# A two-layer decoder: a token load moved ahead of a store, and token sums on tiles of 32x64

**Trace summary.** One profiled execution on the slowest core, in us unless ns is written; L12 is line 12 of the kernel. 1 busy time (PEld: TensorE's weight loads), 2 busy tenths in 40 slices (PEclk: granted clock), 3 DMA queues, 4 the chain that ended last, 5 costly groups with the idle time before them and its releaser, 6 DMA issues. The chain is left out here.

```text
span 1608.4 us, 72839 instructions
## 1 busy us (share of the span) xinstructions
PE 1545.9 (96%) x28420; PEld 1316.6 (82%) x28420; DVE 1224.0 (76%) x3513; ACT 915.4 (57%) x2620; POOL 676.8 (42%) x1068
## 2 busy tenths in 40 slices
PE   7999999999999999999999999999999999999795
PEld 5887788787778888888788787799999999999664
DVE  6889888677777777777777776578888888888664
ACT  5777777643545545554554554566666666666251
POOL 3666656511333333333333333234444444444345
PEclk9999999999999999999999999999999999999998
DMA  3214312111131100111110011121212212122231
GB/s 102 72 46 114 80 54 57 48 54 46 51 73 31 29 26 26 28 27 28 31 29 26 26 30 29 42 60 48 64 48 59 62 44 64 48 59 60 82 114 35
DMA packets 157669, 82.55 MB, mean 51 GB/s; under 512 B 17641, under 2 KB 153115, under 8 KB 157568
## 3 DMA queue, kind: packets, MB, share of 16 engines
q1 hardware_dynamic: 154800, 77.68, 18.0%
q0 software_dynamic: 2048, 3.15, 0.6%
q10 hardware_dynamic: 720, 0.33, 0.1%
HBM read 61.03 MB, written 21.27 MB: 51 GB/s over the span
## 5 line engine op out<-in xcount | busy, mean ns | idle before, releaser
L1493 PE MATMUL bank<-diff_xT,diff_w_score 128*32 128x128 f32 x8192 | 249.1, 273 | 1.7 <-DVE diff_z L1723 0.9
L1493 PEld LDWEIGHTS bank<-diff_xT,diff_w_score 128*32 128x32 f32 x8192 | 219.2, 110 | 25.0 <-issue 19.2
L1618 ACT ACTIVATE diff_keys<-bank 128x512 f32<-128x512 f32 x256 | 152.3, 595 | 148.6 <-PE bank L1493 148.4
L2097 ACT ACTIVATE lat_prob<-bank,lat_neg_max 128x128 f32<-128x128 f32 x512 | 181.1, 367 | 94.5 <-DVE lat_neg_max L2252 93.7
L1808 POOL TENSOR_TENSOR diff_prob<-diff_prob,diff_inv_sum 128x512 f32<-128x512 f32 x64 | 67.0, 1047 | 337.9 <-DVE diff_inv_sum L1711 337.9
L2314 POOL TENSOR_TENSOR lat_prob<-lat_prob,lat_inv_sum 128x512 f32<-128x512 f32 x128 | 133.4, 1042 | 146.3 <-DVE lat_inv_sum L2234 145.4
L2020 PE MATMUL bank<-lat_catT,lat_query 128*128 128x128 f32 x1024 | 139.2, 279 | 2.3 <-ACT lat_query L2108 2.1
L1988 PE MATMUL bank<-lat_catT,lat_w_score 128*128 128x128 f32 x1024 | 137.9, 278 | 3.1 <-issue 2.5
L2008 PE MATMUL bank<-lat_w_vo,lat_ctxT 128*128 128x128 f32 x1024 | 130.3, 275 | 1.1 <-ACT lat_ctxT L2120 1.1
L1988 PEld LDWEIGHTS bank<-lat_catT,lat_w_score 128*128 128x128 f32 x1024 | 124.4, 192 | 4.8 <-issue 3.8
L2020 PEld LDWEIGHTS bank<-lat_catT,lat_query 128*128 128x128 f32 x1024 | 124.4, 192 | 4.7 <-ACT lat_query L2108 3.7
(11 more groups left out here) (274 smaller groups left out, 3688.4 us busy)
## 6 DMA issues: line engine op xcount, KB each, us to landing
lat_c_rep<-cat SPq DMA_DIRECT2D x128, 128.0 KB
stage<-low_y SPq DMA_DIRECT2D x64, 64.0 KB, 1.6
diff_x_rep<-stage SPq DMA_DIRECT2D x128, 32.0 KB, 1.7
lat_c_t<-cat SPq DMA_DIRECT2D x32, 128.0 KB, 2.2
exp_w<-in_L_ffn_w_dram SPq DMA_DIRECT2D x16, 256.0 KB, 3.0
expert_rows<-latw_zeros SPq DMA_DIRECT2D x4, 548.0 KB, 6.5
exp_rows<-expert_rows SPq DMA_DIRECT2D x8, 274.0 KB, 3.6
low_x_t<-in_x_dram SPq DMA_DIRECT2D x32, 64.0 KB, 1.9
```

The lines of the kernel that those rows point to most:

```text
L1493: last = nc.tensor.matmul(ring[(k + d) % 2][at, j * P:(j + 1) * P], w_score[:, H1 * (k // 2) + HS * d + 4 * (k % 2) + j, at], xT[:, :], st ...
L1618: nc.scalar.activation(keys[:, k // 2, 4 * (k % 2):4 * (k % 2) + 4, :].rearrange("p h t -> p (h t)"), ring[(k + d) % 2][:, :], ACT.Copy).t ...
L2097: last = nc.scalar.activation(prob[:, q, m, :], ps_s[q][:, m * T:(m + 1) * T], ACT.Exp, bias=neg_max[:, q, m:m + 1], accum_out=row_sum[:, ...
```

**Starting point.**

| what | value |
|---|---|
| median of 3 runs | 1613.26 us (1611.52 to 1615.08) |
| profiled execution: time, span | 1610.17 us, 1608.4 us |
| mean granted TensorE clock | 0.992 |
| TensorE busy, whole span | 1545.9 us (96%) |
| window 342 to 405 us (most of the feed-forward stage, start of the next): TensorE, VectorE busy | 56.73, 45.48 of 63 us |
| window 700 to 1000 us (differential stage): TensorE, VectorE, ScalarE busy | 298.13, 223.32, 155.85 of 300 us |

**Reference program.**

```python
x = _norm(x + L0_attn(x))              # 16 heads of 8
x = _norm(x + L0_xattn(x, ctx))        # 16 heads of 8, causal
x = _norm(x + L0_ffn(x))               # relu(h)**2 between 128 -> 512 -> 128; h has a low-rank part
x = _norm(x + L1_attn(x))              # differential attention: two sets of 16 heads of 64
x = _norm(x + L1_xattn(ctx, x))        # latent attention, 16 heads of 64
x = _norm(x + L1_ffn(x))               # 8 experts

# L1_attn
a1 = softmax(where(causal, q1 @ k1.T / 8, -1e30)); a2 = softmax(where(causal, q2 @ k2.T / 8, -1e30))
o = (a1 @ v1 - lam * (a2 @ v2)) * (1 - 0.8)
return o @ Wo
```

**Change tried.** In the feed-forward stage each slot issues the load of group g+3 instead of g+2, still ahead of its store of group g-2, also in slot -1, which issued none before. The load of a group waits for the same sum as before. In `mixes` each product is cut into two, one for each half (64) of the 128 output partitions of a bank, so that it has 64 columns of weights and not 128; moving data and outputs are the same.

```diff
         def slot(g, k, m, on):
-            if on(2) and not (isinstance(g, int) and g < 0):
-                self.load(sp, g + 2, (m + 2) % 4)
+            if on(3):
+                self.load(sp, g + 3, (m + 3) % 4)
             if on(-2):
 
                 wait(sp, self.y_done, g - 1)
@@
                 for q in range(4):
                     at = slice(L * q, L * (q + 1))
-                    nc.tensor.matmul(ps_mix[q][:, :], x_rep[at, 0, :], probT[at, d, 0:2 * LO], start=True, stop=False)
+                    for half in (slice(0, D // 2), slice(D // 2, D)):
+                        nc.tensor.matmul(ps_mix[q][half, :], x_rep[at, 0, half], probT[at, d, 0:2 * LO], start=True,
+                                         stop=False)
                 for q in range(4):
                     at = slice(L * q, L * (q + 1))
-                    last = nc.tensor.matmul(ps_mix[q][:, LO:2 * LO], x_rep[at, 1, :], probT[at, d, 2 * LO:WIDE],
-                                            start=False, stop=True)
+                    for half in (slice(0, D // 2), slice(D // 2, D)):
+                        last = nc.tensor.matmul(ps_mix[q][half, LO:2 * LO], x_rep[at, 1, half], probT[at, d, 2 * LO:WIDE],
+                                                start=False, stop=True)
                 last.then_inc(mix_done, 1)
```

**Forecast.** TensorE was taken to set the pace of both touched stages. From 1613.3 us, 4.3 was subtracted for the feed-forward load and 0.5 added for the tiles, giving 1609.5 us, range 1604 to 1617.

**Effect.** The kernel needs nearly the same time, 0.4% less.

| what | before | after |
|---|---|---|
| median, 5 runs each | 1612.86 us | 1606.42 us (1605.3 to 1607.12) |
| profiled execution: time, span | 1610.17, 1608.4 us | 1606.42, 1604.7 us |
| mean granted TensorE clock | 0.992 | 0.989 |

The ratio is 0.996 with a 95% interval of 0.9945 to 0.9974, so the kernel is 4.2 to 8.9 us faster; the medians differ by 6.4 us.

What follows compares the result with a forecast made beforehand.

Steps and rivals of the forecast that it cites:

- the reason given for the load: Feed-forward: the token load stands behind a store in SyncE's queue that waits for normalized rows, but needs only the token sum.
- the load would go out early enough: Feed-forward: put ahead of the store, the load goes out some 2.2 us earlier, which covers more than TensorE's 0.96 us wait.
- the feed-forward term: Feed-forward: nearly all of TensorE's 4.7 us idle before the token transposes comes back, 4.3 us less in the sum.
- eight narrow tiles would run side by side: Differential sums: eight 32x64 tiles run side by side, as seen in the head scores, so nothing is gained in streaming.
- the tile term: Differential sums: added instructions against narrower weight loads, between -3 and +5 us over 64 half pairs, centre +0.5 us.
- The bound of 0.08: Differential sums: twice the instructions may cost up to 0.08 us per half pair, from 0.69 - 0.61.
- The feared other side: Differential sums: doubled instructions issue too slowly, 0.15 us per half pair, 9.6 us in all, 1618.6 us; slower: chance 0.16.

Runs made afterwards that it cites:

- run 64: Not a follow-up run: the words come from "The sums run 64 times", the differential sums running once for each half of the heads of a pair.

**Why the prediction was right, and which terms were off.**

The prediction was 1609.5 us (1604 to 1617), against 1606.42 measured, and it gave a change to the faster side by over 0.2% a chance of 0.50. The direction was right, and so was the reason given for the load. The sizes were not: 3.8 us of gain were forecast and 6.4 came (4.2 to 8.9 by the interval). Both terms of the sum were off to the same side, so nothing cancelled: the load brought more than forecast, and the narrower tiles, counted as a small cost, were a small gain.

**The main cause.** The measured gain is that the feed-forward token load no longer stands in SyncE's program behind a store that waits for normalized rows. With this move alone, and the old tiles, the kernel took 1607.61 us against 1613.28, which is 5.7 of the 6.4 us; with the tiles alone it took 1612.51. In the trace of the whole change the feed-forward stage, counted from its third token transpose, fell from 73.62 to 67.79 us, the load went out 0.74 us after the start of the sum it needs, not 2.72 us, and TensorE's idle time for that transfer fell from 3.9 us to none. The Trainium skill, page "DMA: Bandwidth & Descriptors", section "Anatomy of one DMA — SWDGE (gpsimd) path", states in its account of transfers issued by GpSimd that any semaphore wait happens on the issuing sequencer before dispatch, not in the DMA engines. By that, a wait in front of a store holds every later transfer of the same program, and the trace before agrees for the transfers of SyncE: the store went out at 346.83 and the load 0.73 us later, at 347.56, though the sum that the load itself needs was done at 345.26.

**That the load would go out early enough.** Forecast: about 2.2 us sooner after the sum. Measured: 2.0 us sooner (2.72 - 0.74), enough to cover the whole wait. With the load ahead of the store but waiting for the same normalized rows, the stage from the same mark took 71.00 us, against 67.79 with the whole change and 73.62 before. So the wait for those rows and the turn behind the store both mattered, at 3.2 and 2.6 us.

**The size of the feed-forward term.** This is where the sum was furthest off. It had "4 us less, perhaps 5" (4.3), taken from TensorE's recorded idle time in front of the token transposes (4.7 us, 3.9 of them for the transfer); the stage gave 5.8 us. Nearly all of that lies in the eight slots (one group of tokens each) that hold no work of other stages, 35.62 us before and 29.86 after. An undisturbed slot takes 3.73 us. Against that, the six slots of before with a recorded wait lost 5.1 us where 3.9 were recorded, and the two with none lost 0.67 us all the same. So an interruption costs more than its recorded idle time. One slot shows it: its transpose starts 4.91 us after the one before (344.95 to 349.86), so 1.18 us were lost where 0.96 were recorded as idle. The records tell where the rest goes, by their starts, as the ends of TensorE's records are modelled. In the kernel after, the 16 output products start at 343.58 and the next transpose at 345.37, 1.79 us later, though their record lasts 1.95 us: work that is ready starts 0.16 us before the last record ends. Where TensorE has to wait, that overlap is lost as well, and the next products start 0.27 and not 0.22 us after the transpose. That is some 0.21 us more per interruption. It also fits a slot with no idle time named: its output products started at 342.85 and the next transpose at 344.95, 2.10 us apart and not 1.79, so 0.31 us were lost there.

**That eight narrow tiles would run side by side.** Right: in one part of the differential sums 16 instructions of 512 columns on 32x64 tiles took 1.11 us, where 8 of the same length on 32x128 tiles took 1.14 us. The Trainium skill, page "TensorEngine Tiling (Array Packing)", section "Key Properties", states that different tiles can load weights and multiply in parallel, and this trace agrees by these two numbers.

**The size of the tile term.** Forecast +0.5 us, measured -1.5 us, so the sign was wrong, though -1.5 lies in the -3 to +5 that was allowed: the differential stage went from 610.29 to 608.83 us, and with the tiles alone to 608.79. The sums run 64 times, once for each half of the heads of a pair, in a first part of 512 columns and a second of 256. The first part went from 0.96 to 0.91 us, which is the 0.05 us that was estimated for a shorter weight load (182 to 129 ns); the second, where the doubled instructions show, went from 0.54 to 0.57 us, so they cost 0.03 us and not up to 0.08. The bound of 0.08 compared two different places, the head scores with eight tiles (0.69 us) and the sums with four (0.61). The sums with eight took 0.64 us, so 0.05 of the 0.08 belonged to the head scores. The Trainium skill, page "TensorE: Matmul & The Clock Gate", section "Measured speedup vs the span model", gives about 4 ns per further tile; four more tiles in each of the two instructions of a product make an estimate of 32 ns, and the trace's 0.03 us agrees.

**The feared other side.** That the last of eight tiles would start so late that each of the 64 runs of the sums lost 0.15 us did not happen: one took 1.48 us against 1.50.

**What the two spans hide.** The profiled spans differ by 3.7 us and the medians by 6.4. Stretches without a changed TensorE instruction cost the profiled execution after 3.6 us more (2.23 and 1.36). Of the 2.23, 1.91 stood already at the first feed-forward transpose (312.92 before, 314.83 after). There the other three traces were late too, at 314.44 with the load alone, 314.16 with the tiles alone and 314.53 with the load ahead of the store but waiting for the normalized rows. The load alone and the tiles alone have no edit in common, so this looks like an early trace of before and not like an effect of the change. The rest of the 2.23 came between 315 and 320 us, where the granted clock was 0.66 with the whole change, 0.83 before and 1.00 with the load alone. In the last stretch the last block of latent sums took 5.33 to 5.42 us in all four changed kernels and 3.74 us only before. The profiled run of before (1610.17 us) was also faster than all of the 25 timed runs of before that went with the experiments (1610.74 to 1622.28). Whether most runs of before lose that 1.6 us too was not looked at and stays open.

**What to carry to other kernels.**

Within one issuing engine's program, put a transfer whose condition is met early ahead of one whose condition comes late, if a buffer is free; how much it is worth is read from the next consumer's wait, plus about 0.2 us, as measured here, for every time TensorE is interrupted. Judge a local change by stretches between marked instructions and not by the spans, when the clock differs elsewhere. Narrower tiles with the same streams brought little, here 0.02 us net per 1.5 us of products, about what a shorter first weight load gives less what the added instructions cost; tiles narrower still (32x32) weren't tried.

**What the runs showed of the hardware that was not expected.**

A wait of TensorE costs about 0.2 us beyond its recorded idle time: 1.18 us lost for 0.96 recorded before. With the load ahead of the store but waiting for the normalized rows, two slots together (342.10 to 350.43) took 8.33 us against 7.46 without waits, 0.87 us lost for 0.63 recorded. Doubling the number of tiles at the same streams cost 0.03 us for 16 and not 8 instructions of 256 columns. The granted clock fell for a few microseconds at places that differ from trace to trace with no changed work there, as between 315 and 320 us. The granted clock of a window also did not tell all of TensorE's pace: between 15 and 25 us it was 1.00 both before and with the load alone, yet there one block of 32 instructions (L428) took 1.06 us before and 1.57 us with the load alone, and the kernel with the load alone reached the feed-forward stage 1.5 us later.
